# A gated recurrence behind an attention residual: attention of two time slices per product

**Profiler page.** How to read it: one execution, slowest core, us unless ns; L and a number is a source line. 1 busy time by engine, 2 the same in 40 slices (tenths; PEclk the granted TensorE clock), 3 DMA queues, 4 the chain that set the end, 5 groups by cost and what they waited for, 6 DMA issues and landing times.

```text
span 233.5 us, 8635 instructions
## 1 busy us (share of the span) xinstructions
PE 226.1 (97%) x3438; PEld 204.5 (88%) x3438; DVE 192.7 (83%) x1019; ACT 123.0 (53%) x463; POOL 0.2 (0%) x4
## 2 busy tenths in 40 slices
PE   7999989999999999999999999999999999999993
PEld 4886889998999999999999999999999898989762
DVE  2765598998989898989898989999897888787774
ACT  2254865454556465555555554555555656574442
POOL 0000000000000000000000000000000000000000
PEclk9999999999999999999999999999999999999998
DMA  6999000000000000000000000000002121121222
GB/s 204 385 355 381 8 1 4 3 0 3 4 3 0 3 4 3 4 0 4 3 3 3 0 4 3 0 4 4 3 0 93 48 72 67 55 87 49 90 93 90
DMA packets 9047, 12.49 MB, mean 53 GB/s; under 512 B 816, under 2 KB 8496, under 8 KB 8496
## 3 DMA queue, kind: packets, MB, share of 16 engines
q1 hardware_dynamic: 8464, 11.42, 13.8%
q10 hardware_dynamic: 544, 0.52, 0.7%
HBM read 7.75 MB, written 4.19 MB: 51 GB/s over the span
## 4 chain that ended last, share of the span: by engine, by line
PE 89%; DVE 6%; ACT 2%; issue 1%; ACTq 0%
PE ps L270 70%; PE ps L470 5%; PE ps L307 3%; PE ps L498 3%; PE ps L274 2%; PE ps L295 1%; DVE rh L868 1%; PE ps L328 1%; PE ps L284 1%; ACT r_g L700 1%; DVE w_lo L818 1%; DVE rh L867 1%; DVE xT L832 1%; PE ps L355 1%; DVE vcond L825 0%
## 5 line engine op out<-in xcount | busy, mean ns | idle before, releaser
L270 PE MATMUL ps<-h,u 128*128 128x64 f16 x1512 | 64.0, 194 | 0.5
L270 PEld LDWEIGHTS ps<-h,u 128*128 128x128 f16 x1512 | 53.9, 98 | 7.3 <-issue 1.1
L270 PE MATMUL ps<-x_hi,w_hi 128*128 128x256 f32 x192 | 52.9, 304 | 1.2 <-ACT x_hi L653 0.7
L270 PE MATMUL ps<-x_hi,w_lo 128*128 128x256 f32 x192 | 53.8, 296 | 0.0
L700 ACT ACTIVATE r_g<-ps 128x64 f32<-128x64 f32 x126 | 21.3, 221 | 47.2 <-PE ps L270 46.8
L720 ACT ACTIVATE c_g<-ps 128x64 f32<-128x64 f32 x128 | 21.7, 221 | 36.8 <-PE ps L270 36.7
L868 DVE TENSOR_TENSOR rh<-r_g,hs 128x64 f16<-128x64 f32 x126 | 27.9, 222 | 14.9 <-ACT r_g L700 13.0
L270 PE MATMUL ps<-rh,u 128*128 128x64 f16 x756 | 38.6, 195 | 0.5
L270 PEld LDWEIGHTS ps<-x_hi,w_hi 128*128 128x128 f32 x192 | 35.5, 189 | 2.2 <-issue 1.6
L270 PEld LDWEIGHTS ps<-x_hi,w_lo 128*128 128x128 f32 x192 | 36.4, 189 | 0.0
L270 PEld LDWEIGHTS ps<-rh,u 128*128 128x128 f16 x756 | 30.1, 98 | 6.5 <-DVE rh L868 2.9
(11 more groups left out here) (80 smaller groups left out, 262.0 us busy)
## 6 DMA issues: line engine op xcount, KB each, us to landing
xn<-in_x SPq DMA_DIRECT2D x4, 1024.0 KB, 9.5
out<-turned_back SPq DMA_DIRECT2D x32, 128.0 KB, 2.1
wkv<-in_L_cond_W_kv ACTq DMA_DIRECT2D x2, 256.0 KB, 3.5
wqT<-in_W_qT SPq DMA_DIRECT2D x1, 256.0 KB, 4.3
wp<-in_L_cond_W_proj SPq DMA_DIRECT2D x1, 256.0 KB, 7.2
w_rec<-in_L_cond_U_z SPq DMA_DIRECT2D x1, 256.0 KB, 8.8
w_rec<-in_L_cond_U_r SPq DMA_DIRECT2D x1, 256.0 KB, 8.6
w_rec<-in_L_cond_U SPq DMA_DIRECT2D x1, 256.0 KB, 8.9
```

The source lines that it names most:

```text
L270: return mm(dst, lhsT, rhs, start=False, stop=False, skip_group_check=True)
```

**Old kernel.**

- median of 3 runs: 235.25 us (234.78 to 235.45)
- the profiled execution: 235.28 us, its span 233.5 us
- TensorE busy: 226.1 us, 97% of the span
- VectorE busy: 192.7 us, 83%
- ScalarE busy: 123.0 us, 53%
- granted TensorE clock: 1.00 up to 220 us, 0.91 in the last 13.5 us
- share of the chain that ended last: PE 89%, DVE 6%, ACT 2%
- VectorE, one operation of 128x256 (L838): 0.42 us

**Computes.**

```python
q = (x @ W_q + b_q) ; kv = cond @ W_kv + b_kv        # 16 heads
k, v = [no_op_k, k1], [no_op_v, v1]                  # two keys per row
x = x + softmax(q k) v @ W_proj + b_proj
for t in range(64):                                  # h starts at 0
    z = sigmoid(x[:, t] @ W_z + h @ U_z + cond @ C_z + b_z)
    r = sigmoid(x[:, t] @ W_r + h @ U_r + cond @ C_r + b_r)
    hh = tanh(x[:, t] @ W + (r * h) @ U + cond @ C + b)
    h = (1 - z) * h + z * hh
    out[:, t] = x[:, t] + h
```

**Change tried.** Attention takes 256 columns per product instead of 128. Before the recurrence, the products for slice 0 are made for slices 0 and 1 together for six of the eight groups (three "pairs", twelve products of 256 columns), and for slice 0 alone for the last two (four products of 128 columns); slice 1 of those two follows in steps 2 and 3. Two pairs' results for slice 1 are copied out of the gates' banks by ScalarE (`spared`) and added by VectorE before and in step 0. Slices 2 and 3 are turned in steps 5 to 11, scored together in steps 12 to 24 in tiles of 32 columns, and attended together in steps 15 to 27. Two of the halves of the recurrent weights are made on VectorE instead of ScalarE. The projection pieces are dealt to the steps anew, group by group. Outputs are turned back from step 29 on.

```diff
-        ATTEND_AT = dict(zip((2, 3, 4, 5, 7, 8, 9, 11), [(1, g) for g in range(G)]))
-        SCORE_AT = {}
-        for s in (2, 3):
-            SCORE_AT.update(zip(range(16 * s - 20, 16 * s - 5, 2), [[(s, g)] for g in range(G)]))
-            ATTEND_AT.update(zip([16 * s - 20 + n for n in (2, 3, 6, 7, 10, 11, 14, 15)], [(s, g) for g in range(G)]))
-        TURN_AT = {1: (2, 0), 6: (2, 1), 10: (2, 2), 13: (3, 0), 17: (3, 1), 21: (3, 2), 25: (3, 3)}
-        TURN_LATE = {10: (2, 3)}
-        OUTPUT_LATE = (45, 46, 49, 50, 53, 54, 57, 58, 60, 61, 62)
-        OUTPUT_AT = (47, 51, 55, 59, 63)
+        SCORE_AT = dict(zip((12, 13, 14, 16, 17, 20, 21, 24), range(G)))
+        ATTEND_AT = dict(zip((15, 18, 19, 22, 23, 25, 26, 27), range(G)))
+        TURN_AT = {5: (2, 0), 6: (2, 1), 7: (2, 3), 9: (3, 0), 10: (3, 1), 11: (3, 3)}
+        TURN_LATE = {6: (2, 2), 10: (3, 2)}
+        OUTPUT_LATE = (29, 33, 34, 37, 41, 42, 45, 49, 50, 53, 57, 58, 60, 61, 62)
+        OUTPUT_AT = (63,)
+        X1_START, X1_THIRD, X1_FIRST, X1_SPARED, X1_SECOND = 8, 10, 12, 16, 20
+        LEFT_AT = {2: 6, 3: 7}
...
-            def attend_early(half):
...
+            def attend_early(pair):
+                pe.wait_ge(w1_ready, (4, 4, 8, 8)[pair])
+                pe.wait_ge(n_act, (1, 3, 3, 3)[pair])
+                if pair == 3:
+                    pe.wait_ge(v_ready, 2 * KC)
                 for m in range(KC):
...
+                    for g in range(2):
+                        if pair == 3:
+                            dst, w = attended_at(3, 0, m), w1[:, 0, 6 + g]
+                        else:
+                            dst = ps[:, PAIR_BANK[pair] + m].rearrange("p (s t c) -> p s t c", s=2, t=TS)
+                            w = w1[:, :, 2 * pair + g]
...
-            attend_early(0)
-            attend_early(1)
+            for pair in range(4):
+                attend_early(pair)
             pe.wait_ge(scale_ready, 1)
             v_products(R, IN_BANK)
...
             def attend(t):
...
                 for m in range(KC):
-                    i = mm(ps[:, IN_BANK, m * P:(m + 1) * P], nproj[:, g, m * P:(m + 1) * P], w1[:, s % 2, g],
+                    i = mm(ps[:, IN_BANK, m * 256:(m + 1) * 256], nproj[:, g, m * P:(m + 1) * P], w1[:, :, g],
...
-            BEFORE = [((R, 0, 3),), ((C, 0, 2),), (), ((C, 7, 9),)]
...
+            BEFORE[3] = [((R, 0, 4),), ((C, 0, 5),), ((C, 5, 10),), ((C, 10, 12),)]
+            BEHIND[3] = [((R, 4, 7),), ((R, 7, 10),), ((R, 10, 12), (Z, 0, 2)), ((Z, 2, 12),)]
+            for n in (4, 5):
+                BEFORE[n] = [((R, 0, 4),), ((C, 0, 5),), ((C, 5, 7),), ((C, 7, 9),)]
+                BEHIND[n] = [((R, 4, 7),), ((R, 7, 10),), ((R, 10, 12), (Z, 0, 6)), ((Z, 6, 12), (C, 9, 12))]
+            BEFORE[6] = [((R, 0, 4),), ((C, 0, 2),), ((C, 2, 4),), ((C, 7, 9),)]
...
-            act.wait_ge(n_act, 3)
-            act.wait_ge(v_ready, KC)
+            def spare(pair):
+                act.wait_ge(x1_ready, KC * (pair + 1))
+                at = PAIR_BANK[pair]
+                nc.scalar.copy(spared[:, pair], ps[:, at:at + KC, 256:]).then_inc(spared_ready, 1)
+            spare(0)
+            spare(1)
...
+            for k in range(KC):
+                act.wait_ge(x1_ready, X1_START - 1 + k)
+                round_x1(0, k)
...
             condition(0, C, OUT_BANK)
             condition(1, Z, OUT_BANK)
-            rest_of_u(0, R)
+            for pair in range(3):
+                for m in range(KC):
+                    residual_early(pair, 0, m)
+            dve.wait_ge(attended, KC * 4)
             for m in range(KC):
-                residual_early(0, m, 0, TS)
+                residual_early(3, 0, m, 0, GS)
             for m in range(KC):
-                residual_early(1, m, 0, GS)
+                residual_early(2, 1, m)
             for k in range(KC):
                 rest_of_x1(0, k)
             condition(2, R, IN_BANK)
+            rest_of_w(2, R)
             for m in range(KC):
-                residual_early(1, m, GS, TS)
-            rest_of_u(1, Z)
-            rest_of_u(2, C)
+                residual_early(3, 0, m, GS, TS)
+            dve.wait_ge(u16_ready, 1)
+            rest_of_u(C)
+            for m in range(KC):
+                residual_spared(0, m)
```

More of the change, by code:

```diff
@@ L92, in build @@
         vcond = sb("vcond", [P, 3, KC, B])
+        spared = sb("spared", [P, 2, KC, 256])
         w1 = sb("w1", [P, 2, G, TS * GB])
@@ L145, in build @@
         u_hi_ready = sem("u_hi_ready")
+        u16_ready = sem("u16_ready")
+        spared_ready = sem("spared_ready")
         u_lo_ready = sem("u_lo_ready")
@@ L203, in x_block, with x1_after, attended_at, turns_made @@
             return xT[:, k, s * TS:(s + 1) * TS, g * GB:(g + 1) * GB]
-        ATTEND_AT = dict(zip((2, 3, 4, 5, 7, 8, 9, 11), [(1, g) for g in range(G)]))
-        SCORE_AT = {}
-        for s in (2, 3):
-            SCORE_AT.update(zip(range(16 * s - 20, 16 * s - 5, 2), [[(s, g)] for g in range(G)]))
-            ATTEND_AT.update(zip([16 * s - 20 + n for n in (2, 3, 6, 7, 10, 11, 14, 15)], [(s, g) for g in range(G)]))
-        TURN_AT = {1: (2, 0), 6: (2, 1), 10: (2, 2), 13: (3, 0), 17: (3, 1), 21: (3, 2), 25: (3, 3)}
-        TURN_LATE = {10: (2, 3)}
-        OUTPUT_LATE = (45, 46, 49, 50, 53, 54, 57, 58, 60, 61, 62)
-        OUTPUT_AT = (47, 51, 55, 59, 63)
-        OUTPUT_STEPS = sorted(OUTPUT_LATE + OUTPUT_AT)
[L221 to L228, removed]
+        SCORE_AT = dict(zip((12, 13, 14, 16, 17, 20, 21, 24), range(G)))
[4 more added lines that the diff above has]
+        OUTPUT_AT = (63,)
+        OUTPUT_STEPS = sorted(OUTPUT_LATE + OUTPUT_AT)
+        X1_START, X1_THIRD, X1_FIRST, X1_SPARED, X1_SECOND = 8, 10, 12, 16, 20
+        LEFT_AT = {2: 6, 3: 7}
+        def x1_after(g, k):
+            return X1_SECOND + KC * g + k + 1
+        X1_ALL = x1_after(G - 1, KC - 1)
+        PAIR_BANK = (GATE_BANK[Z], GATE_BANK[C], GATE_BANK[R])
+        def attended_at(pair, s, m):
+            if pair == 3:
+                cols = ps[:, OUT_BANK, m * 256:(m + 1) * 256]
+            else:
+                cols = ps[:, PAIR_BANK[pair] + m, s * 256:(s + 1) * 256]
+            return cols.rearrange("p (t c) -> p t c", t=TS)
         def turns_before(t, late=False):
             return 4 + sum(u < t + late for u in TURN_AT) + sum(u < t for u in TURN_LATE)
+        def turns_made(t, late=False):
+            return turns_before(t, late) + 4 + 1
         block = ctx.enter_context(nc.Block())
@@ L388, in _, with attend_left @@
             n_products(3, 3)
-            def attend_early(half):
-                pe.wait_ge(w1_ready, 4 * half + 4)
-                pe.wait_ge(n_act, 1 + 2 * half)
-                for m in range(KC):
[L394 to L397, removed]
+            def attend_early(pair):
[3 more added lines that the diff above has]
+                    pe.wait_ge(v_ready, 2 * KC)
+                for m in range(KC):
+                    for g in range(2):
+                        if pair == 3:
+                            dst, w = attended_at(3, 0, m), w1[:, 0, 6 + g]
+                        else:
+                            dst = ps[:, PAIR_BANK[pair] + m].rearrange("p (s t c) -> p s t c", s=2, t=TS)
+                            w = w1[:, :, 2 * pair + g]
+                        dst = dst[..., g * GB:(g + 1) * GB]
+                        i = mm(dst, nproj[:, 2 * pair + g, m * P:(m + 1) * P], w,
+                               start=(g == 0 and (pair < 3 or m == 0)), stop=True, skip_group_check=True)
+                    i.then_inc(attended, 1)
+            def attend_left(t):
+                if t in LEFT_AT:
+                    g = LEFT_AT[t]
+                    pe.wait_ge(v_ready, 3 * KC)
+                    pe.wait_ge(x1_ready, X1_SPARED + KC * (g - 6))
+                    for m in range(KC):
+                        i = mm(ps[:, IN_BANK, m * P:(m + 1) * P], nproj[:, g, m * P:(m + 1) * P], w1[:, 1, g],
+                               start=True, stop=True)
                     i.then_inc(attended, 1)
@@ L440, in recur, with scores @@
                         i.then_inc(done[m], 1)
-            def scores_first(t):
+            def scores(t):
                 if t not in SCORE_AT:
                     return
[L446 to L452, removed]
-                   start=True, stop=False, skip_group_check=True)
[L454 to L460, removed]
+                g = SCORE_AT[t]
+                if g == 0:
+                    pe.wait_ge(xT_act, 4 + len(TURN_AT) + len(TURN_LATE))
+                pe.wait_ge(w1_ready, G + g)
+                half = ps[:, OUT_BANK, g % 2 * 256:(g % 2 + 1) * 256]
+                mm(half, ident16[:], far[:].rearrange("p t (u b) -> p u t b", u=1).broadcast_to([P, 2, TS, GB]),
+                   start=True, stop=False, skip_group_check=True)
+                cols = half.rearrange("p (t b) -> p t b", b=GB)
+                for k in range(KC):
```

(157 more changed lines are left out.)

20 lines of the change are left out of this document (10 added, 10 removed).

**After the run.** The kernel now needs 3.8% more time.

The changed kernel takes 244.03 us, median of four executions (242.61 to 245.74), against 235.01 us for the kernel before (234.55 to 235.45): ratio 1.0376, 95% interval 1.0329 to 1.0424. It is slower, by more than was forecast: 239.3 us with a range up to 241.6 us. The profiled execution is one of the two quicker ones, 242.61 us with a span of 240.8 us.

A forecast was written before the change was run, and what follows sets the result against it. The prediction took the round trip through three engines to set the pace from step 11; its terms -0.7 + 2.1 + 0.6 + 2.0 made +4.0 us, so 239.3 us, range 236.6 to 241.6.

The forecast's parts named there:

- the wide attention in steps 15 to 27: Eight steps: 0.9 us attention plus two projection pieces overflow the 0.72 us Z-to-C window by about 0.3 us; costs 2.0 us.
- VectorE's work in front of step 0: Ahead of step 0: more VectorE additions, about 0.4 us each, of which 0.6 us was put on the path.
- The pace of the steps: Steps 11 to 63: the round trip through three engines sets 3.044 us a step; removing TensorE work gives nothing back.
- the earlier outputs: From step 29 on: turning outputs back earlier was to change nothing.
- The first eleven steps: Steps 1 to 11, 1.2 us over pace: taking out most of slice 1's attention gives back about 0.7 us.
- The doubled early products: Ahead of step 0: twelve products of 256 columns and four of 128 add 2.5 us, 2.1 us after some hiding.

**Why the forecast had the right sign and too small a size.**

The forecast was +4.0 us, 239.3 us; measured were 244.03 us in the median and 242.61 us in the profiled execution, 9.0 and 7.3 us over the kernel before. The main cause is TensorE work, and one wait of TensorE, put where the chain of a step or the start of the recurrence waits for it. Between the two profiled executions 4.04 us were lost from the start of the early attention (the products ahead of the recurrence) to step 1, and 4.32 us in steps 12 to 28; the rest gave back 1.02 us. Halving the width of the attention products in steps 15 to 27 took 3.20 us from steps 12 to 28. Halving the width of the early products took 2.49 us from the stretch ahead of step 1. Moving one wait for a weight remainder took 1.68 us from the same stretch. All three together brought the kernel to 236.10 us, 0.5% over the one before.

What failed in the forecast is the size of two terms: 2.0 us for the wide attention in steps 15 to 27, where those steps lost 3.62 us, and 0.6 us for VectorE's work in front of step 0, where a wait that the forecast did not name cost 1.68 us. The steps that score, 0.70 us, had no term.

**The pace of the steps, right.** The forecast said that the round trip through the three engines sets 3.044 us a step, and that the earlier outputs would change nothing. Steps 28 to 63 took 106.53 us before and 106.46 us after. That the pace did not move is shown; that the round trip is what sets it is argued from this.

**The first eleven steps, right in direction.** They were to give back 0.7 us; from step 1 to step 12 it was 0.31 us. Steps 2 and 3 still took 3.37 and 3.38 us: in them the change puts what is left of slice 1's attention together with five projection pieces between the Z and the C products, which stand 1.12 and 1.11 us behind the Z products.

**The doubled early products, right in kind, 0.4 us too small.** The forecast made 2.5 us of more TensorE time and took 2.1 us of it for the path. The early products took 6.29 us for 3.79 us, and with the doubling alone undone 2.49 us came back: nothing of it was hidden.

**What stands in front of step 0, the wrong thing.** The forecast gave 0.6 us to VectorE's additional work. With the early products halved and the one wait moved, all that additional work still in place, the stretch from the early attention to step 1 was 10.84 us, against 10.78 us before: that work cost nothing measurable of its own. What cost was an order: the change has VectorE make the third weight remainder (for gate R) after the columns of step 0, while TensorE waits for all three before its first projection, which needs only the other two. TensorE stood idle 2.39 us for it, and 1.68 us were on the path. The diff shows where the remainder is now made; the wait is a line that the change left as it was. The forecast counted the work on the queue and did not ask who waits for each piece.

**The wide attention in a step, the term that was most mis-sized.** The forecast saw that 0.9 us of attention and two projection pieces do not fit into the 0.72 us between the Z and the C products, put the overflow at 0.3 us, and then let part of it be absorbed: eight times 0.25 us, 2.0 us. The 0.3 us were too small already: two pieces, started 0.12 us apart, take 0.23 us, and 0.9 + 0.23 - 0.72 is 0.41 us. The 0.72 us were not the whole room either: the row that they were read from is of step 21, which had no attention, and in steps with one the kernel before had 0.77 to 0.78 us there at full pace. Measured, the C products moved to 1.18 or 1.19 us behind the Z products, about 0.4 us beyond those 0.78 us, and the steps with such an attention took 3.43 to 3.55 us: 3.62 us more than the same eight steps before, 0.45 us each. None of the overflow was absorbed; VectorE's wider additions make 0.38 us of the loss. Halving the product alone took them back to 3.04 to 3.13 us; halving the additions alone, with the products whole, left them at 3.43 us and more (steps 12 to 28: 52.64 us for 53.02 us). Putting the two pieces behind the C products gave 1.25 us back, not 1.8 us, because TensorE then came late to the next state. So the window was the first limit, and the step as a whole was nearly full as well.

**A term that was not in the sum.** Steps 12 to 28 kept 1.1 us over their old time even with the half product, 0.7 us of it in the eight steps that score. In the changed kernel 0.58 us of what those steps lost stands between the start of the tanh and the next gate Z, where the scoring is done behind the C products. No run isolated the scoring, so its share is argued, not shown.

**The median above the profiled execution.** Two of the four executions of the changed kernel took 2.7 to 3.1 us more than the profiled one, at a mean granted clock of 0.98 to 0.99 instead of 0.998. In an execution of another variant, with the same idle 2.39 us in front of step 0, the granted clock was at 0.50 for some three microseconds behind the idle time, the stretch took 1.56 us more, and the mean granted clock of the execution was 0.99. That the idle time makes part of the spread fits this, but is not shown: the two longer executions have no trace, four other profiled executions with the same idle time kept a granted clock of 1.00 there, and with it cut to 0.48 us (only the wait moved) four executions lay within 1.05 us, but with 0.90 us (all three edits) ten lay within 2.65 us.

**What to carry to other kernels.**

In a recurrence whose pace is a round trip through several engines, work beside the chain is free only as long as it fits the window it stands in; measure that window from the trace, and count an overflow in full: here 0.41 us beyond the window made the step 0.38 us longer. A row in which the window is merely filled gives a lower bound of its size; its end shows only in steps that run late, here between 0.78 us (3.05 us a step) and 0.89 us (3.20 us). A product of twice the columns saved next to nothing here (0.45 us against twice 0.237 us), so merging products only moves time, here onto the start and into the windows. When work is moved between queues, go through every wait on it: one wait for "all three" in front of the first use lasts until the slowest of the three is there (2.39 us here, 1.68 us of them on the path).

**What the runs showed of the hardware.**

Twice the columns cost an f32 product nearly twice the time: sixteen products of 128 columns, 32 records, took 3.79 us, 0.237 us each, and 24 records of 256 columns with 8 of 128 took 6.29 us, so that doubling twelve products cost 2.50 us, 0.21 us more for each.

After 2.39 us without work, behind a stretch in which TensorE was busy without a break, the granted TensorE clock was at 0.50 in one profiled execution, for about three microseconds and with the projections starting every 0.21 us instead of every 0.12 us, and it stayed at 1.00 there in four others with the same idle time (the changed kernel's, and those with the half addition, the half early products and the moved pieces). The page "TensorE: Matmul & The Clock Gate" of the Trainium skill, in its part on the HAM clock gate, says that an idle TensorE falls back to half its clock. The level agrees with the 0.50 of the one execution; the four others show that an idle time of this length does not always bring it about.
